# Masked attention with a normalised residual: the inverse deviation on GpSimd

**Profiler page.** How to read it: one execution, slowest core, us unless ns; L and a number is a source line. 1 busy time by engine, 2 the same in 40 slices (tenths; PEclk the granted TensorE clock), 3 DMA queues, 4 the chain that set the end, 5 groups by cost and what they waited for, 6 DMA issues and landing times.

```text
span 50.7 us, 1779 instructions
## 1 busy us (share of the span) xinstructions
PE 44.8 (88%) x689; PEld 32.7 (65%) x689; DVE 32.5 (64%) x114; ACT 30.6 (60%) x62; POOL 23.6 (46%) x26
## 2 busy tenths in 40 slices
PE   0999977999999999999999999999999989989200
PEld 0328827555769488699698786997566758757000
DVE  3511629955944998969989969999301062559840
ACT  0056802826143999969959959696249899144400
POOL 4700000086018396896948919939958290000000
PEclk9999999999999999999999999999999999999996
DMA  0498997995000011110010110100000000000311
GB/s 0 88 359 229 249 315 220 362 375 208 27 13 0 0 7 1 1 1 13 0 1 1 1 20 0 1 0 13 0 0 0 13 0 0 0 0 0 103 52 52
DMA packets 6087, 3.46 MB, mean 68 GB/s; under 512 B 3136, under 2 KB 5440, under 8 KB 6080
## 3 DMA queue, kind: packets, MB, share of 16 engines
q1 hardware_dynamic: 5360, 2.64, 19.3%
q10 hardware_dynamic: 720, 0.72, 4.4%
HBM read 3.08 MB, written 0.26 MB: 66 GB/s over the span
## 4 chain that ended last, share of the span: by engine, by line
PE 73%; DMA 12%; DVE 4%; ACT 3%; ACTq 2%; issue 1%
PE ps_s L594 21%; PE ps_u L521 13%; DMA qin_sb<-qin 12%; PE ps_u L614 10%; PE ps_s L578 6%; PE ps_s L614 4%; PE ps_s L518 4%; ACT probs L293 2%; PE ps_s L703 2%; PE ps_u L625 2%; PE ps_s L515 2%; DVE y_sb L475 2%; PE ps_u L550 2%; PE ps_u L578 1%; PE ps_u L637 1%
## 5 line engine op out<-in xcount | busy, mean ns | idle before, releaser
L412 DVE CUSTOM_DVE_ANT_0 masked<-ps_u,mask_max 128x512 bf16<-128x512 f32 x32 | 20.5, 687 | 3.5 <-PE ps_u L521 1.4
L260 POOL TENSOR_TENSOR probs<-probs,adj_t_sb 128x512 int32<-128x512 int32 x15 | 18.8, 1274 | 6.6 <-ACT probs L293 6.6
L521 PE MATMUL ps_u<-k_sb,q_sb 32*128 32x512 f32 (+1 forms) x80 | 16.4, 534 | 0.0
L293 ACT ACTIVATE probs<-ps_s 128x512 f32<-128x512 f32 x25 | 13.2, 599 | 4.9 <-PE ps_s L594 4.6
L594 PE MATMUL ps_s<-q_sb,k_sb 32*128 32x128 f32 x160 | 9.9, 281 | 0.0
L594 PEld LDWEIGHTS ps_s<-q_sb,k_sb 32*128 32x128 f32 x160 | 8.7, 186 | 0.4 <-issue 0.4
L521 PEld LDWEIGHTS ps_u<-k_sb,q_sb 32*128 32x128 f32 x80 | 5.9, 184 | 2.9 <-issue 2.1
L244 POOL TENSOR_SCALAR mask_t<-adj_t_sb 128x512 bf16<-128x512 int32 x1 | 1.9, 1930 | 8.0 <-DMA adj_t_sb<-adj_t 8.0
L614 PE MATMUL ps_u<-probs,v_ones 128*32 128x128 f32 x160 | 5.4, 276 | 0.0
L594 PE MATMUL ps_s<-qs,k_sb 32*128 32x128 f32 x72 | 5.2, 279 | 0.0
L594 PEld LDWEIGHTS ps_s<-qs,k_sb 32*128 32x128 f32 x72 | 4.6, 186 | 0.4 <-DVE qs L424 0.4
(11 more groups left out here) (84 smaller groups left out, 54.2 us busy)
## 6 DMA issues: line engine op xcount, KB each, us to landing
adj_sb<-adj SPq DMA_DIRECT2D x4, 256.0 KB, 8.4
adj_t_sb<-adj_t SPq DMA_DIRECT2D x2, 512.0 KB, 8.8
q_sb<-peak SPq DMA_DIRECT2D x20, 0.5 KB, 2.0
qin_sb<-qin ACTq DMA_DIRECT2D x1, 256.0 KB, 6.2
kin_sb<-kin ACTq DMA_DIRECT2D x1, 194.0 KB, 2.9
qin_sb<-qin SPq DMA_DIRECT2D x1, 129.5 KB, 2.7
kin_sb<-kin SPq DMA_DIRECT2D x1, 128.0 KB, 2.9
vin_sb<-vin ACTq DMA_DIRECT2D x1, 128.0 KB, 6.7
```

Of the source, the lines that this page charges most:

```text
L260: nc.gpsimd.tensor_tensor(p, p, adj_t_sb[:, :, tile(m // 2)], ALU.mult).then_inc(pool_masked, 1)
L293: nc.scalar.activation(to, s, ACT.Exp, scale=SCALE).then_inc(exped, 1)
L412: nc.vector.tensor_tensor_reduce(masked[:, g, :], bank_of(m, g)[:], mask_max[:, m // 2, :], 1.0, FLOOR, ALU.add, ALU.max, to).then_inc(uni ...
L521: return nc.tensor.matmul(bank_of(m, g)[:, cols], q_sb[strip(g), m % 2, tile(m // 2)], k_sb[strip(g), m % 2, cols], start=True, stop=True)
```

**Timings so far.**

- median of 3 runs: 52.37 us (52.26 to 52.46)
- profiled execution, its own time: 52.51 us
- its span in the trace: 50.7 us
- granted TensorE clock, mean: 0.991
- busy: PE, DVE, ACT, POOL: 44.8, 32.5, 30.6, 23.6 us
- share of the chain that ended last: PE, DMA, DVE, ACT: 73%, 12%, 4%, 3%
- table load of ScalarE, line 350: 1.28 us, from 41.80 us

**Computes.**

```python
scores = jnp.einsum('bhd,bnhd->bhn', q, k) / np.sqrt(DH)
scores = jnp.where(mask, -1e9, scores)
attn = jnp.where(mask, 0.0, jax.nn.softmax(scores, axis=-1))
out = jnp.einsum('bhn,bnhd->bhd', attn, v).reshape(Bt, d)
z = x + out @ Wo.T + bo
return (z - mean(z)) / jnp.sqrt(var(z) + 1e-5)
```

**Modification.** The sum of variance and epsilon and its power -1/2 are made by GpSimd in two instructions. ScalarE's square root, with the table load in front of it, and VectorE's reciprocal are dropped. The constant epsilon is no longer written to memory by VectorE; a tile of -0.5 is written by GpSimd in its set-up.

```diff
@@ gpsimd
             nc.gpsimd.memset(v_ones[:, :, :, DH:STRIP], 1.0).then_inc(ones_ready, 1)
+            nc.gpsimd.memset(minus_half[:], -0.5).then_inc(half_ready, 1)
...
+            def invert_deviation(part):
+                tiles = slice(PARTS[part].start, PARTS[part].stop)
+                pool.wait_ge(aggregated, tiles.stop)
+                nc.gpsimd.tensor_scalar(var_eps[:, tiles, :], mean_var[:, tiles, 1:2], EPS, None,
+                                        ALU.add).then_inc(var_ready, 1)
+                pool.wait_ge(var_ready, part + 1)
+                nc.gpsimd.tensor_tensor(rstd[:, tiles, :], var_eps[:, tiles, :], minus_half[:, tiles, :],
+                                        ALU.pow).then_inc(rstd_ready, 1)
+
+            pool.wait_ge(half_ready, 1)
+            for part in range(len(PARTS)):
+                invert_deviation(part)
@@ scalar
-            act.wait_ge(eps_ready, 1)
-            nc.scalar.activation(one[:], eps[:], ACT.Sqrt).then_inc(tables_loaded, 1)
-
-            def deviation(part):
-                tiles = slice(PARTS[part].start, PARTS[part].stop)
-                act.wait_ge(aggregated, tiles.stop)
-                nc.scalar.activation(std[:, tiles, :], mean_var[:, tiles, 1:2], ACT.Sqrt,
-                                     bias=eps[:]).then_inc(std_ready, 1)
 
             copy_o(LASTM)
-            deviation(0)
             copy_back(1)
             copy_back(2)
-            deviation(1)
-            deviation(2)
@@ vector
-            nc.vector.memset(eps[:], EPS).then_inc(eps_ready, 1)
...
-            def invert_deviation(part):
-                tiles = slice(PARTS[part].start, PARTS[part].stop)
-                dve.wait_ge(std_ready, part + 1)
-                nc.vector.reciprocal(rstd[:, tiles, :], std[:, tiles, :]).then_inc(rstd_ready, 1)
-
...
-            invert_deviation(0)
             finish(0)
             finish(1)
             moments(1)
             moments(2)
-            invert_deviation(1)
             finish(2)
-            invert_deviation(2)
             finish(3)
```

More of the change, by code:

```diff
@@ L108, in attention_kernel @@
         mean_var = sb("mean_var", [P, BT // P, 2])
-        eps = sb("eps", [P, 1])
         guard = sb("guard", [P, 1])
-        std = sb("std", [P, BT // P, 1])
+        var_eps = sb("var_eps", [P, BT // P, 1])
+        minus_half = sb("minus_half", [P, BT // P, 1])
         rstd = sb("rstd", [P, BT // P, 1])
@@ L120, in attention_kernel @@
         zeroed, consts_ready, ones_ready = sem("zeroed"), sem("consts_ready"), sem("ones_ready")
-        zeros_ready, tables_loaded, eps_ready = sem("zeros_ready"), sem("tables_loaded"), sem("eps_ready")
+        zeros_ready, tables_loaded, half_ready = sem("zeros_ready"), sem("tables_loaded"), sem("half_ready")
         set_up, guard_ready, peak_zeroed = sem("set_up"), sem("guard_ready"), sem("peak_zeroed")
@@ L141, in attention_kernel @@
         stats_ready, aggregated = sem("stats_ready"), sem("aggregated")
-        std_ready, rstd_ready = sem("std_ready"), sem("rstd_ready")
+        var_ready, rstd_ready = sem("var_ready"), sem("rstd_ready")
         y_ready, y_out = sem("y_ready"), sem("y_out")
```

**Effect.** The kernel now needs 1.3% more time.

The changed kernel takes 53.08 us (52.67 to 53.21, 4 runs), the kernel before 52.31 us (52.23 to 52.46, 4 runs); the ratio is 1.0131, with a 95% interval from 1.008 to 1.0182. It is slower by about 0.7 us.

A forecast was written before the change was run, and what follows sets the result against it. The last row tile's chain at the kernel's end was taken to bound it: 0.80 us on GpSimd replacing 0.60 us, plus some 0.05 us delay between parts, 0.25 us over 52.37 us: 52.62 us, between 52.3 and 53.6 us.

The forecast's parts named there:

- its sum: GpSimd's chain at the kernel's end: 0.10 + 0.10 + 0.23 + 0.27 + 0.10 = 0.80 us, against 0.60 us replaced.
- The direction and its cause: Slower by 0.25 us, from the longer GpSimd chain at the end; slower by over 0.5% had chance 0.55.
- the power: GpSimd's power -1/2 at the end, estimated at 0.27 us from a larger select, as no row priced it.
- the addition: GpSimd's addition of epsilon to the variance at the end, estimated at a memset's 0.10 us.
- GpSimd's wait for its own result: Idle time of GpSimd between its two new instructions at the end, put at 0.23 us.
- the two hand-overs: Handing over to GpSimd and back to VectorE at the end, 0.1 us each, after 0.09 us from root to reciprocal.
- The pair with its hand-overs: Addition, own wait, power and both hand-overs between the last moments and the last `finish`: 0.80 us against 0.60 us.
- the queue: Part 1's pair on GpSimd may delay part 2's, by some 0.05 us.
- the range: The predicted time of the changed kernel, between 52.3 and 53.6 us.
- the table load is off the path: Removing ScalarE's table load gains nothing, since ScalarE then idles 1.23 us for TensorE before its last copy of a sum.
- a free inverse deviation: At the end, even this brings the last `finish` forward by only about 0.1 us, as `finish(2)` holds VectorE until 48.25.

**Why the prediction was right, and what of its sum was off.**

**The direction and its cause were right.** The forecast was 52.62 us, a loss of 0.25 us, because two GpSimd instructions take longer between the last moments and the last rows than a square root and a reciprocal. The kernel went from 52.31 to 53.08 us, and the main cause is that stretch: it grew from 0.60 to 1.30 us in the traces, 0.70 us, while the 39.38 us ahead of it, counted from one projection of TensorE near the start, stayed 39.38 us. With every power made twice the stretch grew by another 1.12 us and the time by 0.96 to 1.19 us, so GpSimd is what the end waits for.

**The size was too small by more than half, in two terms of the sum and a third that it did not have.** The first is the power. It was priced at 0.27 us, half of a row of two selects of GpSimd on 128x128 that overlap (one takes 0.29 us by the trace's mean); it takes 0.57 us on a single column. The other terms of the pair were together 0.10 us too long and hid a part of that: the addition was put at 0.10 us, like a memset, and takes 0.23 us; GpSimd's wait for its own result was put at 0.23 us, and it is idle 0.08 us; the two hand-overs were put at 0.10 us each and take 0.09 and 0.03 us. (The 0.09 us from root to reciprocal, after which the hand-overs were priced, was no pure hand-over: VectorE was busy with the rows of the part before until 48.25 us, past the reciprocal's start at 48.17.) The pair with its hand-overs was forecast at 0.80 us and takes about 1.0 us: with the part before the last put back on root and reciprocal, so that one pair alone stood at the end, the stretch measured 1.02 us. That is 0.42 us of the 0.70 us.

**The second is the queue.** The forecast gave 0.05 us to the pair of one part delaying the next. The moments of the last two parts come 0.56 us apart (46.36 and 46.92 us), and a pair holds GpSimd for 0.88 us, so the last part's pair started about 0.3 us late; taking the earlier pair off GpSimd shortened the stretch by 0.28 us, from 1.30 to 1.02 us. With the addition moved to VectorE, a part held GpSimd for 0.57 us, the two powers ran one right behind the other, and the stretch was 0.85 us. Before, the work of a part was divided between two engines, the root 0.29 us on ScalarE and the reciprocal 0.15 us on VectorE, each well under 0.56 us, and no root queued.

**The third lies outside the sum.** About 0.26 us of the changed kernel's time are outside the span of its trace: time less span is 2.04 to 2.11 us, where the kernel before has 1.81 us. With the addition on VectorE it was 1.75 to 1.84 us, so the piece goes with GpSimd's addition; its cause is open. Forecast and measured agree less well than the range suggests: it was 1.3 us wide and held 53.08 us although the sum, in its own stretch, gave 0.25 us for 0.70.

The Trainium skill, page "GPSIMD Engine Reference", section "Instruction dispatch", describes a GpSimd addition of two tensors as first broadcast to the cores and looked up by software, and only then run as a loop over the elements. The trace is in line with a part of the time that does not depend on the size: the addition takes 226 ns on one column and 248 ns on two, so by an estimate from these two nearly all of it is fixed. The power differs, with 571 ns on one column and 726 ns on two, and so, by the same estimate, about 0.42 us fixed.

**That the table load is off the path was right.** ScalarE waited 1.23 us for TensorE behind the load, and without the load it waits 2.75 us for the same matmuls. With the load alone put back into the changed kernel the time was 53.31 us and the stretch at the end 1.29 us: no help, and no harm that can be told from the spread. The Trainium skill, page "ScalarE: Activation LUTs", section "What ACT_TABLE_LOAD costs", gives a load some 1283 ns, and a drain of some 1380 ns with it. The trace agrees with 1.28 us for the load; of a drain it shows nothing, for the trial root behind the load starts 0.01 us after the load's end (41.80 + 1.28 against 43.09 us). The load is a real cost of ScalarE's time, but here it was paid in time that ScalarE did not need.

**That a free inverse deviation could win only about 0.1 us is somewhat too low.** The forecast took it from VectorE being busy with the rows of the part before until 48.25 us and starting the last at 48.35. But those rows themselves started at 47.84 us behind that part's own reciprocal (47.67 to 47.80 us), 0.09 us after the last moments. With both reciprocals free, the two row passes could have started up to about 0.2 us earlier, as an estimate from these rows; no run tested it. It does not change the direction: the most that could be won was still small.

**What to carry to other kernels.**

When small work at the end of a kernel moves to another engine, count two things: how long one item takes there from hand-over to hand-over, and how long it holds that engine against the distance at which the items come. Items that come 0.56 us apart and hold the engine for 0.88 us queue, though the engine is idle for nearly half of the kernel (busy 52%). And a table load is worth nothing to remove where its engine, when the load is done, still waits for other work: here 1.23 us of waiting stood behind the load of 1.28 us.

**What the runs showed of the hardware that had not been expected.**

- A power on GpSimd takes 0.55 to 0.58 us for one value in each partition and 0.70 to 0.73 us for two; the first of a launch is no longer than the next (726 and 700 ns). By an estimate from these, some 0.4 us do not depend on the number of values.
- GpSimd's wait for its own result cost 0.08 us between the addition and the power, a third of the 0.23 us idle that stood between its set-up's memsets and selects.
- The landing of one input transfer, issued at 1.64 us in both traces, differed by 0.82 us between the two profiled executions (5.38 and 6.20 us from issue), more than the whole effect of the change. A single trace's span would have called the change neutral; only the piece of the trace that the change touches, beside the median of several runs, showed it.
- The time of an execution is 1.74 to 1.84 us above its span in the kernels without an addition on GpSimd at the end, and 1.99 to 2.11 us in all but one execution (1.81 us) of those with it. A piece of 0.2 to 0.3 us thus lies where no trace shows it.
